# A graph network on one core: three projections between two passes over edges, one after the other or interleaved

## The chip, the core and the metric

The kernel runs on 1 core of one Trainium2 chip. The metric is the device time of one execution in microseconds (us). The engines are TensorE (PE, with its weight loads PEld), VectorE (DVE), ScalarE (ACT), GpSimd (POOL) and SyncE (SP, which issues most of the plain DMAs). Each has its own queue of instructions, worked off in order; they wait for each other on semaphores.

## The reference

Four graph layers work on x, 3125 nodes by 256 features in f32, with 50000 edges. Each is x = x + layer(relu(layernorm(x))). The change lies at the end of layer 1 and the start of layer 2:

```python
# layer 1, from its second convolution on (h: 3125 x 512, after the first Gelu)
y = gcn_conv(h, edge_index, W2, b2)          # D^-1/2 (A + I) D^-1/2 (h @ W2) + b2
y = layer_norm(gelu(y), gamma2, beta2)       # over 512 features
y = y @ Wm2 + bm2                            # 512 -> 256
z = x_copy @ Ws + bs + y
...
x = x + z
h = relu(layernorm(x))                       # over 256 features
# layer 2, its first convolution
h = x @ W                                    # 256 -> 256, then summed over edges with edge weights
```

## The kernel before, in words

The 3125 nodes are 25 tiles of 125 partitions. A convolution is a pass over edges (`sum_over_edges`, L944): GpSimd gathers 128 rows of a DRAM table per step by an indirect DMA (L902), TensorE multiplies them with a 0/1 selector (L969), VectorE adds the sum to a tile's row (L1003); there are 416 such steps in a pass. Between passes stand projections. `project` (L1030) is one block of instructions for all engines, with a barrier at its end. For each tile a feeding engine writes `tile_in`, TensorE turns it (128 x 125 transposes into PSUM, L1058), an engine copies the turned tile to `xt` in SBUF, TensorE multiplies it by the weights (L1070), and a finishing engine reads the product from PSUM. `tile_in`, `xt`, the turned bank and the product bank have two halves, used in turn; TensorE's queue is turn(t), multiply(t-1) and so on, in loops over pairs of tiles.

The changed stretch has three such blocks behind the pass over `table2`:

- `l1q` (L1373): VectorE scales a tile of `acc` by `dis1` (L1114), TensorE turns four blocks, VectorE copies (L1101), TensorE multiplies by `w2` (4 products of 512 columns, L1070) and adds `b2` by a product of one row of ones (L1073), ScalarE takes Gelu from PSUM into `acc` (L1374), VectorE takes statistics (L1144).
- `l1o` (L1376): a layer norm over the statistics of all 25 tiles comes first: VectorE's small operations (`norm_vector`, L484), ScalarE's Sqrt (`norm_root`, L513), VectorE's reciprocal and product. Then ScalarE applies it (L1119, Identity) into `tile_in`, TensorE turns and multiplies by `wm2` (256 columns), VectorE adds to `x` (L1202) and takes the statistics of `x`.
- `l2a` (L1379): again the norm of all 25 tiles first, then ScalarE applies it with Relu, TensorE turns two blocks and multiplies by `l2w1`, VectorE copies to `acc`, and SyncE stores each tile to `table3` (L1198).

An f32 transpose is recorded as one weight load and one matmul; an f32 product as two weight loads and two matmuls, called half-passes below. Behind `l2a` the pass over `table3` (L1381) adds into `acc`, and the block after it (L1386 to L1454), whose code is written out for all 25 tiles, reads `acc` in `bias` (L1417).

Of the kernel before, what the change touches and what calls it, by code (L numbers as in the profile page):

```python
# [28 lines left out]
ALU = mybir.AluOpType  # L29
ACT = mybir.ActivationFunctionType  # L30
# [4 lines left out]
D = 256  # L35
H = 512
P = 125
TILES = NODES // P
# [16 lines left out]
EPS = 1e-5  # L55
# [83 lines left out]


def gnn(nc, x_in, src_in, dst_in, ew_in, L0_W, L0_b, g1, be1, g2, be2, Wm1, bm1, W1, b1, W2, b2, Wm2, bm2,
        Ws, bs, L2_W1, L2_b1, L2_W2, L2_b2, L3_Ws, L3_Wt, L3_wa, L3_Wfc, L3_bfc, out):
    ctx = ExitStack()
    with ctx:
# [3 lines left out]
        def sem(name):  # L148
            return ctx.enter_context(nc.semaphore(name))
# [4 lines left out]
        bank = [ctx.enter_context(nc.psum_tensor(f"bank{i}", [128, 512], F32)) for i in range(8)]  # L154
# [5 lines left out]
        table3 = dram("table3", (NODES, D))  # L160
# [69 lines left out]
        def node_rows(table, t, lo, hi):  # L230
            return at(by_tile(table), t, lo, hi)
# [798 lines left out]
        def project(name, src, kt, w, n, bias, finish, on_scalar, aug=None, scale=None, store=None,  # L1030
# [14 lines left out]
                stored = sem(f"{name}_stored")  # L1045
            if touch is not None:
                touched = sem(f"{name}_touched")
            if norm is not None:
                own, seen, rooted = (sem(f"{name}_{s}") for s in ("own", "seen", "rooted"))
            copy = nc.vector if on_scalar else nc.scalar  # L1050
            with nc.Block() as block:
# [149 lines left out]
        def add_to_x(t, o):  # L1201
            return nc.vector.tensor_tensor(at(x, t, 0, D), o, at(x, t, 0, D), ALU.add)  # L1202
# [155 lines left out]
        with nc.Block() as block:  # L1358
            @block.vector
            def _(dve):  # L1360
# [25 lines left out]
        with nc.Block() as block:  # L1386
# [493 lines left out]
```

## Time and profile before

| what | us |
|---|---|
| median of 3 runs (4817.85 to 4824.64) | 4824.32 |
| the profiled execution | 4816.87 |
| its span, first to last instruction | 4815.1 |
| TensorE busy in the span | 4297.3 (89%) |
| VectorE busy | 3252.8 (68%) |
| ScalarE busy | 1537.6 (32%) |
| GpSimd busy | 3113.9 (65%) |

Busy times of TensorE overlap, since matmuls are pipelined and their ends are modelled; distances between starts are the safer reading. The granted clock is TensorE's, 1.00 being 2.4 GHz and 0.50 being 1.2 GHz. In a timeline row the bracket gives the idle time of that engine ahead of the instruction and what ended it; a group "x8" is eight instructions merged, whose duration is that of all. "Issue" is idle time in which the engine waited for nothing that the profile shows.

### The profile page before, as it was taken

To read this page: it belongs to the slowest core of one execution; us is meant where nothing else is said; L and a number is where in the kernel's file an instruction comes from. 1 tells how busy PE (TensorE), PEld (TensorE's weight loads), DVE (VectorE), ACT (ScalarE), POOL (GpSimd) and SP (SyncE) were. 2 spreads that over 40 slices of the span, in tenths; PEclk is the share of its full clock that TensorE was granted. 3 is DMA by queue.
4 is the path that set the end of the run, shared out by engine and by line. 5 is a ranking of instruction groups with operands and counts; after the bars stand their busy time and mean duration, and the time that the engine had idled before them with its cause. 6 is when DMAs were issued, how large, how long until landed. Compare 5 with 4: busy or idle time off the path is not lost. (4 is left out here: it accounts for less than half of the span.)

```text
span 4815.1 us, 83930 instructions
## 1 busy us (share of the span) xinstructions
PE 4297.3 (89%) x14285; PEld 2481.0 (52%) x14286; DVE 3252.8 (68%) x9216; ACT 1537.6 (32%) x5801; POOL 3113.9 (65%) x3148
## 2 busy tenths in 40 slices
PE   4998999939999988889978889798888999889997
PEld 2665655516555422223553334333336888768775
DVE  7676999958888567775345555655544666468886
ACT  4432322222232100000220000100016777667775
POOL 2886777727777367773037776677745777457775
PEclk9999999969999999999975565655569999999998
DMA  3101333323333267773023333333323333267775
GB/s 97 14 2 16 102 103 102 103 66 103 103 103 103 82 183 209 210 210 109 0 78 105 105 105 96 99 105 105 105 72 115 104 105 104 78 171 203 205 205 173
DMA packets 204723, 536.56 MB, mean 111 GB/s; under 512 B 57249, under 2 KB 78812, under 8 KB 204533
## 3 DMA queue, kind: packets, MB, share of 16 engines
q0 software_dynamic: 173600, 493.12, 36.3%
q1 hardware_dynamic: 28238, 41.30, 2.7%
q10 hardware_dynamic: 2820, 1.43, 0.1%
q8 instruction: 22, 0.36, 0.0%
q14 instruction: 43, 0.35, 0.0%
HBM read 502.01 MB, written 33.39 MB: 111 GB/s over the span
## 5 line engine op out<-in xcount | busy, mean ns | idle before, releaser
L902 POOL DMA_INDIRECT G<-table,stage x2080 | 1999.7, 961 | 1103.7 <-issue 631.5
L969 PE MATMUL bank<-G,sel 128*125 128x256 f32 (+2 forms) x4160 | 1916.4, 554 | 219.6 <-DMA G<-table,stage 117.4
L969 PEld LDWEIGHTS bank<-G,sel 128*125 128x125 f32 x4160 | 790.2, 230 | 1452.9 <-DVE sel L916 596.6
L1003 DVE TENSOR_TENSOR acc<-bank,acc 125x258 f32 (+2 forms) x1248 | 638.6, 512 | 425.7 <-PE bank L969 383.3
L1224 PE MATMUL bank<-G,acc 125*128 125x416 f32 x1600 | 701.4, 519 | 86.8 <-ACT acc L1260 84.3
L874 ACT ACTIVATE stage<-src_idx 128x4 int32 (+1 forms) x416 | 82.6, 201 | 1503.8 <-PE bank L969 1464.3
L902 POOL DMA_INDIRECT G<-table_src,stage x416 | 408.5, 982 | 198.6 <-issue 101.5
L1260 ACT ACTIVATE acc<-acc,G 125x128 f32<-125x128 f32 x800 | 281.3, 391 | 723.2 <-DVE acc L1234 710.3
L902 POOL DMA_INDIRECT G<-table_pt,stage x416 | 402.3, 967 | 127.8 <-issue 113.6
L596 POOL DMA_INDIRECT records_s<-acc x225 | 301.4, 1340 | 149.9 <-issue 149.9
L1538 DVE SCALAR_TENSOR_TENSOR G<-bank,wa_b 128x258 f32<-128x258 f32 x624 | 263.9, 423 | 195.3 <-PE bank L1522 190.9
L1224 PEld LDWEIGHTS bank<-G,acc 125*128 125x128 f32 x1600 | 296.4, 191 | 155.1 <-ACT acc L1260 89.4
L1522 PE MATMUL bank<-G,ident 128*128 128x258 f32 x1248 | 376.0, 382 | 0.0
L1242 DVE TENSOR_SCALAR G<-iota_n,G 125x416 f32<-125x416 f32 x800 | 365.7, 457 | 0.0
L1005 DVE SCALAR_TENSOR_TENSOR x<-bank,small,x 125x256 f32 x416 | 201.3, 484 | 206.6 <-PE bank L969 180.8
L1519 PE MATMUL bank<-acc 125*128 x832 | 278.7, 417 | 18.8 <-DVE G L1538 9.7
L916 DVE TENSOR_SCALAR sel<-iota_n,dst_loc,ew 128x125 f32<-128x125 f32 x832 | 285.3, 344 | 6.4 <-issue 3.3
L914 DVE TENSOR_SCALAR sel<-iota_n,dst_loc 128x125 f32<-128x125 f32 x832 | 260.6, 314 | 36.0 <-PEq L529 36.0
L1519 PE MATMUL bank<-hbuf,acc 125*128 x832 | 258.7, 392 | 9.0 <-DVE G L1538 6.0
L1522 PEld LDWEIGHTS bank<-G,ident 128*128 128x128 f32 x1248 | 238.7, 191 | 35.7
L1775 PE MATMUL bank<-G,acc 128*125 128x256 f32 x832 | 254.8, 388 | 0.3 <-DVE x L1824 0.3
L1504 PE MATMUL bank<-ident,acc 128*125 128x128 f32 x832 | 226.9, 273 | 8.7 <-DVE acc L1499 8.7
(283 smaller groups left out, 5578.6 us busy)
## 6 DMA issues: line engine op xcount, KB each, us to landing
G<-table,stage POOLq DMA_INDIRECT x2080, 2.8
G<-table_pt,stage POOLq DMA_INDIRECT x416, 2.8
G<-table_src,stage POOLq DMA_INDIRECT x416, 3.8
table<-acc SPq DMA_DIRECT2D x25, 250.0 KB
table<-acc SPq DMA_DIRECT2D x50, 125.0 KB
records_s<-acc POOLq DMA_INDIRECT x225, 2.7
table<-acc SPq DMA_DIRECT2D x5, 629.9 KB
table_pt<-hbuf SPq DMA_DIRECT2D x25, 126.0 KB
```

Source lines behind the costliest of these rows:

```text
L596: pool.indirect_dma_start(records_s, bass.IndirectOffsetOnAxis(ap=adr_s[:, c:c + 1], axis=0), rec_in_s[:, c, :], None).then_inc(sent[h], 16)
L902: pool.indirect_dma_start(gathered(width, r), None, table, bass.IndirectOffsetOnAxis(ap=stage[:, r:r + 1], axis=0))\
L914: return nc.vector.tensor_scalar(sel[:, r % NSEL, :], iota_n[:, 0:P], col(local, c, 1, 128), None, ALU.is_equal)
L916: return nc.vector.tensor_scalar(sel[:, r % NSEL, :], iota_n[:, 0:P], col(local, c, 1, 128), col(weight, c, 1, 128), ALU.is_equal, ALU.mult)
L969: nc.tensor.matmul(bank[r % NPS][0:P, 0:width], sel[:, r % NSEL, :], gathered(width, r), start=True, stop=True).then_inc(summed, 1)
L1003: nc.vector.tensor_tensor(row, summed_in, row, ALU.add).then_inc(added, 1)
L1224: nc.tensor.matmul(bank[into][:, 0:CHUNKS], aside_part[:, r % 8, :], aside_chunk[:, r % 4, :], start=isinstance(j, int) and j == 0, stop=i ...
L1242: nc.vector.tensor_scalar(aside_chunk[:, r % 4, :], iota_n[0:P, :], col(chunk_d, j), None, ALU.is_equal)\
L1260: nc.scalar.activation(aside_part[:, r % 8, :], aside_hot[:, r % 8, :], ACT.Copy, scale=col(values, j))\
L1519: last = nc.tensor.matmul(bank[r % NPS][:, 0:WPT], turned_sel[r % NPS], at(own_rows, tile, 0, WPT), start=True, stop=not on_pe)
L1522: last = nc.tensor.matmul(bank[r % NPS][:, 0:WPT], ident[:, :], gathered(width, r, 0, WPT), start=False, stop=True)
L1538: nc.vector.scalar_tensor_tensor(z, bank[r % NPS][:, 0:WPT] if on_pe else z, 0.0, wa_b[:, :], ALU.max, ALU.mult, accum_out=escore[:, c:c + ...
```

## The change

The three blocks become one, `settle`, written out tile by tile. Each engine goes through steps u and in each step does its parts for tiles that lie behind u by a fixed lag: the tile of `l1q` is turned at lag 0 and multiplied at lag 1, that of `l1o` at 10 and 11, that of `l2a` at 18 and 19. The layer norms are computed for five tiles at a time (`BUNCH`): VectorE's `view`, ScalarE's `root`, VectorE's `norm`. `b2` is spread over the partitions once by a product at the start, copied by ScalarE to `b2_all`, and added by VectorE's `z`, which also scales by `dis1` while it reads the product from PSUM; TensorE turns `acc` directly. Gelu then works in place in `acc`. The products of `l1q` keep two banks for turning and two for the product; the streams of `l1o` and `l2a` have one of each (banks 4 to 7). The result of `l2a` goes to `sums2`, a view of `hbuf`, instead of `acc`; the pass over `table3` adds there, and `bias` reads there. `copy_o`, `copy_l` and `apply_l` are written like `copy_q` and `apply_o`, `turn_l` like `turn_o`.

```diff
@@ -1045,7 +1045,7 @@
-            if norm is not None:
+            if norm is not None and not normed:
                 own, seen, rooted = (sem(f"{name}_{s}") for s in ("own", "seen", "rooted"))
...
@@ -1370,15 +1370,218 @@
         sum_over_edges(table2, H, biases=(bs_r[0:1, :], bm2_r[0:1, :]))
-        project("l1q", acc, 4, w2, H, b2_r,
-                lambda t, o: nc.scalar.activation(at(acc, t, 0, H), o, ACT.Gelu), on_scalar=True,
-                scale=dis1, stats_of=(acc, H))
-        project("l1o", acc, 4, wm2, D, None, add_to_x, on_scalar=False, stats_of=(x, D), norm=ACT.Identity)
-
-
-        project("l2a", x, 2, l2w1, D, None, lambda t, o: nc.vector.tensor_copy(at(acc, t, 0, D), o), on_scalar=False,
-                norm=ACT.Relu, norm_scale=dis2, store=(table3, acc, D))
-        sum_over_edges(table3, D, weight=ew, biases=(l2b2_r[0:1, :],))
+        sums2 = hflat[:, 0:TILES * D].rearrange("p (a b) -> p a b", a=TILES)
+
+        def settle():
+            BUNCH = 5
+            LATER, LAST = 10, 18
...
+            xt_o = flat[:, 2 * H:4 * H].rearrange("p (a b) -> p a b", a=2)
+            in_l = flat[0:P, 4 * H:5 * H].rearrange("p (a b) -> p a b", a=2)
+            xt_l = flat[:, 5 * H:6 * H].rearrange("p (a b) -> p a b", a=2)
+            b2_all = flat[0:P, 6 * H:7 * H]
+            rstd_l, nmr_l = small[0:P, 5, :], small[0:P, 6, :]
+
+            def steps(parts):
+
+                for u in range(TILES + LAST + 2):
+                    for lag, part in parts:
+                        if 0 <= u - lag < TILES:
+                            part(u - lag)
+
+            with nc.Block() as block:
+                @block.tensor
+                def _(pe):
+                    nc.tensor.matmul(bank[7][0:P, :], ones[0:1, 0:P], b2_r[0:1, :], start=True, stop=True).then_inc(b2_spread, 1)
+
+                    def turn_q(t):
+                        wait_if(pe, copied, t + (base - 1))
+                        for k in range(4):
+                            last = nc.tensor.transpose(bank[t % 2][:, k * P:(k + 1) * P], at(acc, t, 128 * k, 128 * (k + 1)),
+                                                       ident[0:P, 0:P])
+                        last.then_inc(turned, 1)
+
+                    def multiply_q(t):
+                        pe.wait_ge(copied, t + (base + 1))
+                        wait_if(pe, finished, t + (base - 1))
+                        for k in range(4):
+                            last = nc.tensor.matmul(bank[2 + t % 2][0:P, :], xt[:, t % 2, k * P:(k + 1) * P], w2[:, k, :],
+                                                    start=(k == 0), stop=(k == 3))
+                        last.then_inc(multiplied, 1)
+
+                    def turn_o(t):
+                        pe.wait_ge(o_fed, t + 1)
+                        wait_if(pe, o_copied, t)
+                        for k in range(4):
+                            last = nc.tensor.transpose(bank[4][:, k * P:(k + 1) * P], tile_in[0:P, t % 2, 128 * k:128 * (k + 1)],
+                                                       ident[0:P, 0:P])
+                        last.then_inc(o_turned, 1)
+
+                    def multiply_o(t):
+                        pe.wait_ge(o_copied, t + 1)
+                        wait_if(pe, x_added, t)
+                        for k in range(4):
+                            last = nc.tensor.matmul(bank[5][0:P, 0:D], xt_o[:, t % 2, k * P:(k + 1) * P], wm2[:, k, :],
+                                                    start=(k == 0), stop=(k == 3))
+                        last.then_inc(o_multiplied, 1)
+
...
+                    def multiply_l(t):
+                        pe.wait_ge(l_copied, t + 1)
+                        if t == 0:
+                            pe.wait_ge(b2_kept, 1)
+                        wait_if(pe, l_kept, t)
+                        for k in range(2):
+                            last = nc.tensor.matmul(bank[7][0:P, 0:D], xt_l[:, t % 2, k * P:(k + 1) * P], l2w1[:, k, :],
+                                                    start=(k == 0), stop=(k == 1))
+                        last.then_inc(l_multiplied, 1)
+                    steps(((0, turn_q), (1, multiply_q), (LATER, turn_o), (LATER + 1, multiply_o), (LAST, turn_l),
+                           (LAST + 1, multiply_l)))
+
+                @block.scalar
+                def _(act):
+                    act.wait_ge(b2_spread, 1)
+                    nc.scalar.activation(b2_all, bank[7][0:P, :], ACT.Copy).then_inc(b2_kept, 1)
+
+                    def copy_q(t):
+                        act.wait_ge(turned, t + (base + 1))
+                        wait_if(act, multiplied, t + (base - 1))
+                        nc.scalar.activation(xt[:, t % 2, 0:4 * P], bank[t % 2][:, 0:4 * P], ACT.Copy).then_inc(copied, 1)
+
+                    def gelu(t):
+                        act.wait_ge(finished, t + (base + 1))
+                        nc.scalar.activation(at(acc, t, 0, H), at(acc, t, 0, H), ACT.Gelu).then_inc(ready, 1)
+
+                    def apply_o(t):
+                        act.wait_ge(o_normed, t // BUNCH + 1)
+                        wait_if(act, o_turned, t - 1)
+                        nc.scalar.activation(tile_in[0:P, t % 2, 0:H], at(acc, t, 0, H), ACT.Identity,
+                                             bias=col(nmr, t), scale=col(rstd, t)).then_inc(o_fed, 1)
+
...
+                    def root(t, rstd_, viewed, rooted):
+                        if t % BUNCH == BUNCH - 1:
+                            r = rstd_[:, t + 1 - BUNCH:t + 1]
+                            act.wait_ge(viewed, t // BUNCH + 1)
+                            nc.scalar.activation(r, r, ACT.Sqrt).then_inc(rooted, 1)
...
+                    steps(((0, copy_q), (4, root_o), (LATER + 2, root_l), (2, gelu), (LATER - 1, apply_o), (LATER, copy_o),
+                           (LAST - 1, apply_l), (LAST, copy_l)))
+
...
+                    def link(*made):
+                        for ins in made:
+                            done[0] += 1
+                            ins.then_inc(own, 1)
+                        dve.wait_ge(own, done[0])
+
+                    def view(t, width, rstd_, nmr_, viewed):
+                        if t % BUNCH == BUNCH - 1:
+                            a, b = t + 1 - BUNCH, t + 1
+                            low, high = stats[0:P, a:b, 1], stats[0:P, a:b, 4]
+                            r, m, avg = rstd_[:, a:b], nmr_[:, a:b], mean[:, a:b]
+                            link(nc.vector.tensor_tensor(m, low, high, ALU.subtract),
+                                 nc.vector.tensor_tensor(r, stats[0:P, a:b, 2], stats[0:P, a:b, 5], ALU.add),
+                                 nc.vector.tensor_tensor(avg, low, high, ALU.add))
+                            link(nc.vector.scalar_tensor_tensor(m, m, 0.25, m, ALU.mult, ALU.mult),
+                                 nc.vector.tensor_scalar(r, r, 1.0 / width, EPS, ALU.mult, ALU.add))
+                            link(nc.vector.tensor_tensor(r, r, m, ALU.add))
+                            nc.vector.tensor_scalar(m, avg, -0.5, None, ALU.mult).then_inc(viewed, 1)
+
+                    def norm(t, rstd_, nmr_, scale, rooted, normed):
+                        if t % BUNCH == BUNCH - 1:
+                            a, b = t + 1 - BUNCH, t + 1
+                            r, m = rstd_[:, a:b], nmr_[:, a:b]
+                            dve.wait_ge(rooted, t // BUNCH + 1)
+                            link(nc.vector.reciprocal(r, r))
+                            if scale is not None:
+                                link(nc.vector.tensor_tensor(r, r, scale[:, a:b], ALU.mult))
+                            nc.vector.tensor_tensor(m, m, r, ALU.mult).then_inc(normed, 1)
+
+                    def z(t):
+                        if t == 0:
+                            dve.wait_ge(b2_kept, 1)
+                        dve.wait_ge(multiplied, t + (base + 1))
+                        nc.vector.scalar_tensor_tensor(at(acc, t, 0, H), bank[2 + t % 2][0:P, :], col(dis1, t), b2_all,
+                                                       ALU.mult, ALU.add).then_inc(finished, 1)
+
+                    def stats_o(t):
+                        dve.wait_ge(ready, t + (base + 1))
+                        ins = nc.vector.bn_stats(at(stats, t, 0, 6), at(acc, t, 0, H))
+                        link(ins)
+                        view(t, H, rstd, nmr, o_viewed)
+
+                    def add_o(t):
+                        dve.wait_ge(o_multiplied, t + 1)
+                        add_to_x(t, bank[5][0:P, 0:D]).then_inc(x_added, 1)
+                        dve.wait_ge(x_added, t + 1)
+                        ins = nc.vector.bn_stats(at(stats, t, 0, 6), at(x, t, 0, D))
+                        link(ins)
+                        view(t, D, rstd_l, nmr_l, l_viewed)
+
...
+                    steps(((4, norm_o), (LATER + 2, norm_l), (1, z), (3, stats_o), (LATER + 1, add_o), (LAST + 1, keep_l)))
+
+                @block.sync
+                def _(sp):
+                    for t in range(TILES):
+                        sp.wait_ge(l_kept, t + 1)
+                        sp.dma_start(node_rows(table3, t, 0, D), at(sums2, t, 0, D)).then_inc(l_stored, 16)
+                    sp.wait_ge(l_stored, 16 * TILES)
+        settle()
+        sum_over_edges(table3, D, weight=ew, dest=sums2, biases=(l2b2_r[0:1, :],))
 
         b_spread, biased, bent, bent_turned, bent_copied, mid_multiplied, mid_done, mid_stored = (sem(f"mid_{s}") for s in (
             "spread", "biased", "bent", "turned", "copied", "multiplied", "done", "stored"))
@@ -1416,7 +1619,7 @@
 
                 def bias(t):
                     wait_if(dve, bent_turned, t - 3)
-                    nc.vector.scalar_tensor_tensor(bent_in[t % 4], at(acc, t, 0, D), col(dis2, t), bank[7][0:P, 0:D],
+                    nc.vector.scalar_tensor_tensor(bent_in[t % 4], at(sums2, t, 0, D), col(dis2, t), bank[7][0:P, 0:D],
```

## Rows read from the trace of the kernel before

**Rows 1.** Busy tenths of TensorE in 40 equal slices of the span

```profile
PE   4998999939999988889978889798888999889997
```

**Rows 2.** Windows: start:end length, each engine's busy time and count, clock, DMA, GB/s

```profile
2236.00:2361.00 125.00, 124.56 (x340) 50.78 (x338) 38.38 (x68) 14.73 (x25) 0.00 (x0) 1.00 0.00 0
...
2364.00:2372.00 8.00, 6.28 (x21) 5.05 (x22) 0.66 (x3) 3.98 (x6) 0.00 (x0) 0.50 0.00 0
2372.00:2423.00 51.00, 51.00 (x282) 44.26 (x280) 17.43 (x46) 28.16 (x44) 0.00 (x0) 1.00 0.00 0
...
2500.00:2990.00 490.00, 436.10 (x784) 182.43 (x784) 268.49 (x781) 19.52 (x95) 369.71 (x391) 0.56 0.36 105
```

**Rows 3.** Timeline of l1q: start, us, engine, line, instruction, idle before it

```profile
2254.58 0.65 PE L1058 MATMUL bank<-ident,tile_in 125*128 125x125 f32 x4
...
2255.93 0.19 PEld L1070 LDWEIGHTS bank<-w,G 128*125 128x125 f32 x1 [0.24 <-issue]
...
2258.59 1.12 PE L1073 MATMUL bank<-b_r,ones 1*125 1x512 f32 x2
2259.64 0.41 PEld L1058 LDWEIGHTS bank<-ident,tile_in 125*128 125x128 f32 x4 [0.76 <-issue]
```

**Rows 4.** Timeline of l1o, and of the block behind the next pass

```profile
2395.30 0.59 PE L1058 MATMUL bank<-ident,tile_in 125*128 125x125 f32 x4
...
2397.46 0.59 PE L1058 MATMUL bank<-ident,tile_in 125*128 125x125 f32 x4
...
3005.50 0.38 PE L1396 MATMUL bank<-ident,tile_in 125*128 125x125 f32 x2
...
3006.59 0.38 PE L1396 MATMUL bank<-ident,tile_in 125*128 125x125 f32 x2
```

**Rows 5.** Timeline where l1q and where l1o begin

```profile
2234.72 3.70 PE L1070 MATMUL bank<-w,G 128*125 128x512 f32 x8 [0.74 <-DVE G L1101]
...
2362.19 1.28 ACT L515 ACT_TABLE_LOAD   x1 [0.99 <-PEq L1051]
...
2363.48 0.23 ACT L515 ACTIVATE small<-small 125x25 f32<-125x25 f32 x1
...
2365.18 1.93 PE L1058 MATMUL bank<-ident,tile_in 125*128 125x125 f32 x8 [4.62 <-ACT tile_in L1119]
```

**Rows 6.** Groups by line and shape: busy us, mean ns of one, idle before

```profile
L1119 ACT ACTIVATE tile_in<-acc,small 125x512 f32 x20 | 16.3, 813 | 20.2 <-PE bank L1058 20.2
L1103 ACT ACTIVATE G<-bank 128x500 f32<-128x500 f32 x25 | 14.2, 567 | 2.4 <-PE bank L1058 2.4
L1144 DVE BATCH_NORM_STATS2 stats<-acc x20 | 13.7, 683 | 0.0
...
L1119 ACT ACTIVATE tile_in<-x,small 125x256 f32 x20 | 12.0, 600 | 11.1 <-PE bank L1058 11.1
...
L1202 DVE TENSOR_TENSOR x<-bank,x 125x256 f32 x22 | 9.3, 424 | 30.9 <-PE bank L1070 30.9
...
L1003 DVE TENSOR_TENSOR acc<-bank,acc 125x512 f32 x416 | 287.6, 691 | 123.7 <-PE bank L969 98.2 <-issue 20.1
...
L1005 DVE SCALAR_TENSOR_TENSOR x<-bank,small,x 125x256 f32 x416 | 201.3, 484 | 206.6 <-PE bank L969 180.8 <-issue 24.3
```

**Rows 7.** Timeline of l1o's start, and from its end to the next pass

```profile
2367.65 3.78 PE L1070 MATMUL bank<-wm,G 128*125 128x256 f32 x8 [0.54 <-ACT G L1103]
...
2419.48 3.62 PE L1070 MATMUL bank<-wm,G 128*125 128x256 f32 x16
...
2427.22 1.17 PE L1058 MATMUL bank<-ident,tile_in 125*128 125x125 f32 x4 [4.12 <-ACT tile_in L1119]
...
2460.29 1.89 PE L1070 MATMUL bank<-l2w,G 128*125 128x256 f32 x8
...
2467.56 1.18 PE L934 MATMUL bank<-l2b_r,ones 1*125 1x256 f32 x2 [5.38 <-PEq L1051]
```

**Rows 8.** Waits in the pass over table3, 2500 to 2900: us, times, longest

```profile
POOL G L902 <- issue: 97.5, 320, 0.3
```

More of the change, by code:

```diff
@@ L1381, in gnn, with turn_l, copy_o, apply_l @@
-        sum_over_edges(table3, D, weight=ew, biases=(l2b2_r[0:1, :],))
+        sums2 = hflat[:, 0:TILES * D].rearrange("p (a b) -> p a b", a=TILES)
+        def settle():
+            BUNCH = 5
+            LATER, LAST = 10, 18
+            base = projected[0]
+            projected[0] += TILES
+            o_normed, o_fed, o_turned, o_copied, o_multiplied, x_added = (sem(f"settle_o_{s}") for s in (
+                "normed", "fed", "turned", "copied", "multiplied", "added"))
+            l_normed, l_fed, l_turned, l_copied, l_multiplied, l_kept, l_stored = (sem(f"settle_l_{s}") for s in (
+                "normed", "fed", "turned", "copied", "multiplied", "kept", "stored"))
+            b2_spread, b2_kept, own = sem("settle_b2_spread"), sem("settle_b2_kept"), sem("settle_own")
+            o_viewed, o_rooted, l_viewed, l_rooted = (sem(f"settle_{s}") for s in (
+                "o_viewed", "o_rooted", "l_viewed", "l_rooted"))
+            xt_o = flat[:, 2 * H:4 * H].rearrange("p (a b) -> p a b", a=2)
[39 more added lines that the diff above has]
+                        last.then_inc(o_multiplied, 1)
+                    def turn_l(t):
+                        pe.wait_ge(l_fed, t + 1)
+                        wait_if(pe, l_copied, t)
+                        for k in range(2):
+                            last = nc.tensor.transpose(bank[6][:, k * P:(k + 1) * P], in_l[:, t % 2, 128 * k:128 * (k + 1)],
+                                                       ident[0:P, 0:P])
+                        last.then_inc(l_turned, 1)
+                    def multiply_l(t):
[3 more added lines that the diff above has]
+                        wait_if(pe, l_kept, t)
+                        for k in range(2):
+                            last = nc.tensor.matmul(bank[7][0:P, 0:D], xt_l[:, t % 2, k * P:(k + 1) * P], l2w1[:, k, :],
[19 more added lines that the diff above has]
+                                             bias=col(nmr, t), scale=col(rstd, t)).then_inc(o_fed, 1)
+                    def copy_o(t):
+                        act.wait_ge(o_turned, t + 1)
+                        wait_if(act, o_multiplied, t - 1)
+                        nc.scalar.activation(xt_o[:, t % 2, 0:4 * P], bank[4][:, 0:4 * P], ACT.Copy).then_inc(o_copied, 1)
+                    def apply_l(t):
+                        act.wait_ge(l_normed, t // BUNCH + 1)
+                        wait_if(act, l_turned, t - 1)
+                        nc.scalar.activation(in_l[:, t % 2, :], at(x, t, 0, D), ACT.Relu,
+                                             bias=col(nmr_l, t), scale=col(rstd_l, t)).then_inc(l_fed, 1)
+                    def copy_l(t):
+                        act.wait_ge(l_turned, t + 1)
+                        wait_if(act, l_multiplied, t - 1)
+                        nc.scalar.activation(xt_l[:, t % 2, 0:2 * P], bank[6][:, 0:2 * P], ACT.Copy).then_inc(l_copied, 1)
+                    def root(t, rstd_, viewed, rooted):
[3 more added lines that the diff above has]
+                            nc.scalar.activation(r, r, ACT.Sqrt).then_inc(rooted, 1)
+                    def root_o(t):
+                        root(t, rstd, o_viewed, o_rooted)
+                    def root_l(t):
+                        root(t, rstd_l, l_viewed, l_rooted)
+                    steps(((0, copy_q), (4, root_o), (LATER + 2, root_l), (2, gelu), (LATER - 1, apply_o), (LATER, copy_o),
+                           (LAST - 1, apply_l), (LAST, copy_l)))
+                @block.vector
+                def _(dve):
+                    done = [0]
+                    def link(*made):
[42 more added lines that the diff above has]
+                        view(t, D, rstd_l, nmr_l, l_viewed)
+                    def norm_o(t):
+                        norm(t, rstd, nmr, None, o_rooted, o_normed)
+                    def norm_l(t):
+                        norm(t, rstd_l, nmr_l, dis2, l_rooted, l_normed)
+                    def keep_l(t):
+                        dve.wait_ge(l_multiplied, t + 1)
+                        nc.vector.tensor_copy(at(sums2, t, 0, D), bank[7][0:P, 0:D]).then_inc(l_kept, 1)
+                    steps(((4, norm_o), (LATER + 2, norm_l), (1, z), (3, stats_o), (LATER + 1, add_o), (LAST + 1, keep_l)))
[5 more added lines that the diff above has]
+                    sp.wait_ge(l_stored, 16 * TILES)
```

## The prediction

> **What bounds the kernel now.** I read the slices of the page first, then the windows around the changed stretch, the timeline of its three blocks, the groups by line, and last the waits of the pass behind it. The changed stretch runs from 2234.72 to 2462.18 us, three blocks called l1q, l1o and l2a here. The slices [rows 1] show a busy TensorE there (8, 9 and 9 tenths in the slices 18 to 20 of 40, counted from 0), and the windows [rows 2] say at which clock: in l1q it is busy 124.56 of 125.00 us at a granted clock of 1.00 (2.4 GHz), in the body of l1o 51.00 of 51.00, but in the 8 us where l1o begins 6.28 at 0.50 (1.2 GHz), after 4.62 us without a matmul [rows 5]. VectorE is busy 38.38 us of l1q's 125 and ScalarE 14.73. So the stage is TensorE's own work, plus two heads in which TensorE waits for a layer norm over all 25 tiles and then restarts slowly. The next pass over edges does not hang on TensorE: GpSimd issues 320 gathers in 400 us, one in 1.25, and each time stands idle 0.3 for its own issue only [rows 8], at a clock of 0.56 that leaves TensorE 436 of 490 us busy [rows 2].
>
> **TensorE's work in one tile.** In l1q the transposes of one tile start at 2254.58 and those of the next at 2259.64, 5.06 us [rows 3]. The weight loads inside the 512-wide product come every 0.43 us (0.19 and an idle 0.24), eight half-passes are 8 x 0.43 = 3.43. The bias product, one row deep, runs from 2258.59 to the next transposes at 2259.64: 1.05 us, and the weight load behind it stood idle for 0.76 us where the others stood 0.24, so it costs its neighbours something too. In l1o a tile takes 2397.46 - 2395.30 = 2.16 us and holds four transposes and eight half-passes of 256 columns [rows 4]. At half of 0.43 these are 8 x 0.215 = 1.72, which leaves 0.43 for four transposes. The block behind the next pass, written out tile by tile without a loop, does two transposes and four half-passes in 3006.59 - 3005.50 = 1.09 us [rows 4], the same columns at the same price. A tile of l1q without its bias is then 3.43 + 0.43 = 3.86, and the bias is worth 5.06 - 3.86 = 1.20 us (1.05 if its neighbours gain nothing). The merged tile costs 3.86 + 2.16 + 1.08 = 7.10 us of TensorE, 177 for 25.
>
> **What goes.** The first product of l1q starts at 2234.72 [rows 5] and the last one of l2a ends at 2460.29 + 1.89 = 2462.18 [rows 7]: 227.5 us. (a) Bias: 25 x 1.20 = 30.0. (b) Head of l1o: TensorE idle 4.62 us before 2365.18 [rows 5]; from there to 2423.10 (2419.48 + 3.62 [rows 7]) it needs 57.9 us for 25 x 2.16 = 54.0, so 3.9 more for the slow clock and the first hand-overs. (c) Head of l2a: idle 4.12 before 2427.22 [rows 7], then 34.96 us for 25 x 1.08 = 27.0, so 8.0 more, from the start and from a loop in which ScalarE feeds, copies and feeds again. Together 30.0 + 4.6 + 3.9 + 4.1 + 8.0 = 50.6 us.
>
> **What comes, and what hides it.** Start: in l1q the first product waits for a scaling by VectorE, two tiles' transposes (0.86) and then still 0.74 for a copy [rows 5]; now it waits for the spread of b2 (1.12, as the bias in [rows 3]) and two copies by ScalarE, the b2 bank and the first turned tile (0.57 each [rows 6]): 2.3 us against 1.6 and the scaling. Bounds -0.5 and +1; I take 0. ScalarE per tile: three copies of at most 0.57, applications 0.81 and 0.60, and a Gelu that now reads SBUF, at most the 0.81 of the application of that width [rows 6]: 3.9 us. Gelu and Sqrt each need their own table: the load before the Sqrt took 1.28 us and the Sqrt 0.23 [rows 5]. Sqrt now comes ten times, and by the order of steps seven of them stand between two Gelus and one more behind the last Gelu: 15 loads against one. So ScalarE has 25 x 3.9 + 15 x 1.28 + 10 x 0.23 = 119 us of work under TensorE's 177. In the worst step (copy, load, Sqrt, load, Gelu, the rest) it has 3.9 + 2.8 = 6.7 against 7.10, and a whole step lies between a copy and the product that reads it. I take 0; without that cover the loads cost up to 15 x 1.28 = 19.2. That Identity and Relu run on Gelu's table is shown nowhere: if not, two loads more in each of 18 steps, 46 us, still bring ScalarE only to 165. VectorE per tile: z between 0.69 (a 512-wide addition from PSUM) and 0.75 (that plus the 0.06 by which a third operand costs more at 256: 484 against 424), statistics 0.68 and about 0.42, the addition to x 0.42, the copy to sums2 the same [rows 6], 2.7 us; each of ten bunch norms adds a chain that with ScalarE's root is no longer than the head of l2a, 4.12 [rows 7]: 25 x 2.7 + 10 x 4.1 = 109 us of 177. Behind its waits stand z and the copies; for z TensorE has two banks, for the copies a step. At 0.
>
> The Trainium skill speaks against this order: "ScalarE: Activation LUTs", section "Table sets: the hidden batching unit", says to do all activations of one table set before those of another, and its section "What ACT_TABLE_LOAD costs" prices a switch at 2.66 us, drain included, by an estimate from that page 15 x 2.66 = 40 us of ScalarE's time here. The trace agrees on the 1283 ns of the load itself; behind it the Sqrt starts as the load ends [rows 5]. If all of it reached TensorE the time would be 4778 + 40 = 4818 by that page's price.
>
> Between groups: TensorE changes 150 times between the six groups of a step. [Rows 4] show products and transposes alternating at their bare price in two blocks; with the waits of three streams I allow 0 to 0.05 us each, 0 to 7 us, and take 1.7, nearer to the rows. Tail: the last seven tiles of the third stream run alone, at l2a's mean of 34.96/25 = 1.4 us at worst instead of 1.08, 2.2 us; and the last norm, again no longer than that head of 4.12, stands against three queued steps of 1.1: 0.8 us. Bounds 0 and 3.0; that mean holds the slow start of l2a, so I take 2.5 for both. The stores of table3 stay one per tile behind its copy, and the idle 5.38 us before the next block's first matmul [rows 7] stays. The next pass adds into sums2 instead of acc: VectorE is busy there 268 us for 391 gathers [rows 2], 0.69 each under GpSimd's 1.25. At 0.
>
> **Sum.** -50.6 + 1.7 + 2.5 = -46.4 us. The profiled execution took 4816.87 us, 1.8 around a span of 4815.1, so it would take 4770; the median of the three runs shown is 4824.32, 7.5 us above it, and gives 4778, which I forecast.
>
> **Rivals.** *A: part of ScalarE's switches and of the hand-overs lands on TensorE.* Place: the single banks 4 to 7, whose copies stand behind loads and Gelu in ScalarE's queue. For it: ScalarE's worst step is within 0.4 us of TensorE's. Against: the step of slack. With all 15 loads exposed 4778 + 19 = 4797; range 4788 to 4809. *B, the other side: lockstep at the bunches.* VectorE waits at the head of a step for ScalarE's root, the root waits for VectorE's chain, and z, Gelu and the copies stand behind both. If TensorE ran dry there as it does ahead of l1o and l2a, each of ten roots would cost an idle 4.4 us (4.62, 4.12) and a restart at 0.50 (6.28 us busy [rows 2], half of it lost, 3.1): 75 us, 4778 + 75 = 4853. It is slower than before from 46.4/10 = 4.6 us per root on. Against: TensorE has 3.9 to 7.1 us of other work queued per step. *C: the streams don't overlap in effect,* each tile's copies being waited for. The starts show those waits: 0.74 in l1q [rows 5], 0.54 in l1o [rows 7], which I take for the third stream as well, 25 x 1.82 = 45.5 us: 4823, no change. Against: each copy and its product lie a step apart in the queue.
>
> **How the numbers follow.** Forecast 0.76 (4764 to 4788: the bias at 1.05, 0 to 7 us between groups, both values of the time before), A 0.12, C 0.05, B 0.07. The range for 8 in 10 is 4762 to 4802, which takes in the likelier half of A. About 0.2% (9.6 us) is what a measurement of this kernel can tell from no change: faster 0.76 + 0.12 = 0.88, same 0.05, slower 0.07.
>
> **What would show it.** Right: one stretch of some 180 us with TensorE's clock at 1.00 throughout and busy 0.97 or more; one tile's transposes 7.1 to 7.3 us apart in the middle; 15 table loads in it, with hardly any idle time of TensorE put down to a ScalarE copy; no bias product but the one at the start. Wrong: TensorE idle at every fifth tile or clock windows of 0.50 inside the stage (B), hand-over waits in every tile (C), or another spacing of the gathers in the next pass.

## The result, and the profile after

The changed kernel takes 4772.61 us in the median of four runs (4771.72 to 4781.07), the kernel before 4821.68 beside it: a ratio of 0.9902, 95% interval 0.9886 to 0.9918, some 40 to 55 us less. The forecast was 4778 in a range of 4762 to 4802. Its sign, its mechanism and its two large terms, the bias and the heads, held. Three small terms missed, and ScalarE's cover failed in one place; these misses partly cancel, so that the sum is nearer than its small terms are, which is luck.

The profiled execution of the changed kernel, 4781.07 us, is the slowest of its four. Its pass over `table2`, ahead of the change, ended 8.9 us later than in the profile of before; in another profile of the same code (*changed_again*) it ended 0.7 us later than before's, so that is not the change. So the stage itself is compared here: from the first product of `w2` to the end of the last product of `l2w1`, and from there (the exit) to the first matmul of the next pass. Before it is 227.46 and 5.38 us [rows 5, 7]. After, the first product starts at 2243.59, the last ends at 2426.88 + 1.10 = 2427.98 and the next pass starts at 2431.47: 184.39 and 3.49. That is 43.1 + 1.9 = 45.0 us less, where the sum said 46.4. From that matmul to the end of the span both profiles take 2347.5 us (the other runs 2345.0 to 2351.7), so nothing behind the exit makes a difference between them.

Slices of the page of the changed kernel, TensorE's busy tenths in 40 parts of the span. Counted from 0, the slices 18 to 20, in which the stage lies, are 8, 9, 7 here and 9, 9, 7 in [rows 1] (the prediction's 8, 9, 9 are the slices 17 to 19). A slice of some 120 us is too coarse to show the change:

```profile
PE   4999999939999988888979999788978999889997
```

Windows of the changed kernel, in the columns of [rows 2]: start:end length, busy us of PE, PEld, DVE, ACT, POOL with counts, granted clock, DMA share, GB/s.

```profile
2243.59:2427.98 184.39, 179.07 (x742) 116.49 (x742) 77.76 (x219) 101.10 (x174) 0.00 (x0) 1.00 0.06 17
...
2280.00:2330.00 50.00, 50.00 (x199) 30.88 (x198) 21.85 (x60) 28.55 (x44) 0.00 (x0) 1.00 0.00 0
2330.00:2380.00 50.00, 50.00 (x212) 33.02 (x211) 21.17 (x55) 29.22 (x51) 0.00 (x0) 1.00 0.05 16
2380.00:2400.00 20.00, 18.79 (x105) 16.04 (x104) 11.91 (x49) 16.16 (x30) 0.00 (x0) 1.00 0.11 34
2400.00:2416.00 16.00, 14.87 (x82) 12.66 (x80) 7.64 (x25) 8.89 (x20) 0.00 (x0) 1.00 0.14 43
2416.00:2424.00 8.00, 6.03 (x30) 4.33 (x28) 2.12 (x5) 3.84 (x9) 0.00 (x0) 1.00 0.24 75
```

The reader is to see a clock of 1.00 in every window, where l1o began at 0.50 [rows 2], and a TensorE with no idle time at all from 2280 to 2380, where first two and from about 2330 on all three streams run. It is busy 179.07 of 184.39 us (0.97; before, 216.03 of 227.46). What idle time there is lies behind 2380, when the first stream has run out. The timeline of TensorE in the middle (start, us, engine, line, instruction, idle before it), answering to [rows 3, 4]:

```profile
2337.84 0.59 PE L1414 MATMUL bank<-ident,acc 125*128 125x125 f32 x4
2338.27 3.60 PE L1422 MATMUL bank<-w,G 128*125 128x512 f32 x8
2341.70 0.59 PE L1430 MATMUL bank<-ident,tile_in 125*128 125x125 f32 x4
2342.13 1.89 PE L1438 MATMUL bank<-wm,G 128*125 128x256 f32 x8
2343.86 0.38 PE L1446 MATMUL bank<-ident,G 125*128 125x125 f32 x2
2344.08 1.03 PE L1456 MATMUL bank<-l2w,G 128*125 128x256 f32 x4
2344.94 0.59 PE L1414 MATMUL bank<-ident,acc 125*128 125x125 f32 x4
```

A step is 2344.94 - 2337.84 = 7.10 us, the predicted price to the last digit, with no idle time at any of its six changes of group (at each, the next start comes before the recorded end). All that TensorE waited for inside the stage is in its waits, 2242 to 2435 (who waits <- for whom: us in total, times, longest):

```profile
PE bank L1456 <- DVE hbuf L1574: 4.1, 8, 1.1
...
PE bank L1430 <- ACT G L1485: 1.2, 1, 1.2
PE bank L1422 <- ACT G L1470: 0.2, 1, 0.2
```

Groups of the stage by line and shape, in the columns of [rows 6]:

```profile
L1479 ACT ACTIVATE tile_in<-acc,small 125x512 f32<-125x512 f32 x25 | 20.1, 802 | 0.0
L1549 DVE SCALAR_TENSOR_TENSOR acc<-bank,small,G 125x512 f32<-125x512 f32 x25 | 18.8, 750 | 63.9 <-PE bank L1422 63.9
...
L1474 ACT ACTIVATE acc<-acc 125x512 f32<-125x512 f32 x25 | 15.6, 624 | 0.1
...
L1502 ACT ACT_TABLE_LOAD x8 | 10.3, 1283 | 0.1
...
L1474 ACT ACT_TABLE_LOAD x7 | 9.0, 1283 | 0.1
...
L1409 PE MATMUL bank<-b_r,ones 1*125 1x512 f32 x2 | 1.1, 624 | 1.2 <-PEq L956 1.2
```

There are 8 + 7 = 15 table loads, as the prediction counted them from the order of steps, and one bias product (its two half-passes). ScalarE is busy 101 us and VectorE 78 under TensorE's 179.

The next pass was forecast unchanged, and is: its gathers show the same idle time as in [rows 8], 320 in 400 us.

```profile
POOL G L902 <- issue: 97.5, 320, 0.3
```

### The profile page after: what moved, and what is told of

It is laid out like the page before. It is cut to its first block and busy times, and to the rows that moved or that the text cites. A ratio compares the mean times of both kernels' runs of the same rounds, so it can differ in the third digit from the quotient of the medians.

```text
span 4779.0 us, 83154 instructions
## 1 busy us (share of the span) xinstructions
PE 4268.3 (89%) x14237; PEld 2470.4 (52%) x14238; DVE 3257.4 (68%) x9269; ACT 1570.9 (33%) x5849; POOL 3115.3 (65%) x3148
## 5 line engine op out<-in xcount | busy, mean ns | idle before, releaser
L1003 DVE TENSOR_TENSOR acc<-bank,acc 125x258 f32 (+1 forms) x832 | 462.0, 555 | 195.8 <-PE bank L969 173.6
L1003 DVE TENSOR_TENSOR hbuf<-bank,hbuf 125x256 f32 x416 | 176.5, 424 | 228.4 <-PE bank L969 203.2
```

The costliest lines, as they stand in the source:

```text
L1003: nc.vector.tensor_tensor(row, summed_in, row, ALU.add).then_inc(added, 1)
```

## The experiments

Each kernel is compared by its stage and its exit. In 8 of the 13 profiled executions the stage began at a granted clock of about 0.6 and its first product took longer than 3.70 us; that shift is taken off in the table's third column, since it is in the rows (how it was found is told under *changed_again*). Times are medians of so many runs; the last column but one is stage and exit against before's 232.84.

| kernel | stage | without the slow start | exit | sum against before | time (runs), before beside it |
|---|---|---|---|---|---|
| before | 227.46 | 227.46 | 5.38 | 0 | |
| changed kernel | 184.39 | 184.39 | 3.49 | -45.0 | 4772.61 (4), 4821.68 |
| bias_out | 199.40 | 197.70 | 5.36 | -29.8 | 4796.56 (4), 4826.74 |
| bias_back | 216.00 | 214.30 | 3.49 | -15.1 | 4810.29 (10), 4826.74 |
| streams_apart | 221.59 | 221.59 | 3.50 | -7.8 | 4819.51 (10), 4826.74 |
| apart_whole_norm | 222.63 | 220.93 | 3.50 | -8.4 | 4815.30 (10), 4826.74 |
| no_switch | 184.68 | 182.98 | 3.49 | -46.4 | 4777.29 (1), 4824.02 |
| norm_each_tile | 185.70 | 185.70 | 3.47 | -43.7 | 4779.72 (1), 4824.02 |
| two_banks | 181.21 | 179.29 | 5.08 | -48.5 | 4771.44 (1), 4824.02 |
| shorter_lags | 184.05 | 182.35 | 3.49 | -47.0 | 4780.61 (1), 4824.02 |
| changed_again | 186.51 | 184.39 | 3.48 | -45.0 | 4781.62 (4), 4827.06 |
| two_queues | 179.31 | 179.31 | 5.99 | -47.5 | 4776.46 (4), 4827.06 |
| tighter | 180.36 | 178.66 | 4.90 | -49.3 | 4777.50 (4), 4827.06 |

**What the bias alone is worth** (*bias_out*: the kernel before, without the bias product; it leaves `b2` out of the sum).

```diff
-        project("l1q", acc, 4, w2, H, b2_r,
+        project("l1q", acc, 4, w2, H, None,
```

> The kernel before with the one-row bias product of its first projection left out (b2 is not added). Theory (TensorE's work bounds that block, the bias costs 1.20 us per tile with what its neighbours lose): the first block is 30 us shorter and the time 4821.7 - 30 = 4792. If only the bias product's own 1.05 us go: 4795. Rival (the block's pace is set by the round of turn, copy and product, the bias lies beside it): the same time, within 5 us.

Measured: ratio 0.9944 (0.9927 to 0.9960), stage 227.46 - 197.70 = 29.8 us shorter. The timeline of l1q shows tiles 3.87 us apart, where they were 5.06 [rows 3]:

```profile
2281.27 0.59 PE L1058 MATMUL bank<-ident,tile_in 125*128 125x125 f32 x4
2281.70 3.60 PE L1070 MATMUL bank<-w,G 128*125 128x512 f32 x8
2285.14 0.59 PE L1058 MATMUL bank<-ident,tile_in 125*128 125x125 f32 x4
```

So 1.19 us a tile, not the 1.05 that the bias product itself occupies: its neighbours' idle time counts. The heads stay in this run: idle 4.61 and 4.13 us ahead of l1o and l2a.

**The same from the other side** (*bias_back*: the changed kernel, with a bias product in each tile again; `b2` is then in the sum twice).

```diff
-                                                    start=(k == 0), stop=(k == 3))
+                                                    start=(k == 0), stop=False)
+                        last = nc.tensor.matmul(bank[2 + t % 2][0:P, :], ones[0:1, 0:P], b2_r[0:1, :], start=False, stop=True)
```

> The changed kernel with the one-row product of b2 put back into each product of the first stream (b2 is then in the sum a second time). Theory (TensorE bounds the merged block without slack): 25 x 1.20 = 30 us more, 4772.6 + 30 = 4803, the middle tiles 8.3 us apart instead of 7.10. Rival (hand-overs leave TensorE slack that would take it up): under 15 us more.

Measured: ratio 0.9968 (0.9959 to 0.9978), stage 214.30 - 184.39 = 29.9 us longer, and a middle tile takes 8.30 us in place of 7.10. The bias costs the same inside the interleaved block as outside it: TensorE has no slack there that would take it up.

**The interleaving alone** (*streams_apart*: the three streams one after the other in the same block, the second and third still with one bank for turning and one for the product).

```diff
-            LATER, LAST = 10, 18
+            LATER, LAST = 30, 58
```

> The changed kernel with lags 30 and 58 instead of 10 and 18, so that the three streams run one after the other inside the one block; norms still of five tiles, b2 still by VectorE. Theory (interleaving hides the hand-overs of streams that have one turned bank and one product bank): the last stream alone takes 1.71 us a tile instead of 1.08, as the tail of the changed kernel shows, 17 tiles more of it, 11 us; the second alone takes its eight half-passes, 0.28, 0.42 and 0.15 = 2.57 instead of 2.16, 10 us; together 21, 4794. Rival (the gain is the bias and the early norms alone, interleaving adds nothing): 4773.

Measured: ratio 0.9987 (0.9977 to 0.9996), stage 37.2 us longer, not 21. The tiles cost what was expected, 2.64 us in the second stream and 1.71 in the third (2.57 and 1.71 expected). The expectation missed the heads: with norms of five tiles I had thought them gone, and they came back. TensorE's timeline at the second stream's start, windows behind the start of the second and of the third stream, and TensorE's waits:

```profile
2337.62 1.10 PE L1430 MATMUL bank<-ident,tile_in 125*128 125x125 f32 x4 [4.95 <-ACT tile_in L1479]
```

```profile
2337.60:2345.00 7.40, 6.43 (x22) 4.98 (x23) 0.85 (x2) 3.87 (x7) 0.00 (x0) 0.59 0.00 0
...
2412.00:2425.00 13.00, 9.99 (x36) 6.98 (x37) 2.64 (x8) 7.00 (x17) 0.00 (x0) 0.74 0.13 41
```

```profile
PE bank L1456 <- DVE hbuf L1574: 9.5, 24, 0.6
PE bank L1438 <- DVE x L1202: 5.4, 20, 0.7
...
PE bank L1430 <- ACT G L1485: 4.6, 5, 1.0
```

The first application stands behind the last Gelu and its root in ScalarE's queue, so TensorE is idle 4.95 us and restarts at a clock of 0.59; the third stream does the same (2.8 us, then 0.74). A stream alone feels its single product bank in nearly every tile, for a copy or an addition of VectorE. And four of the five waits for a ScalarE copy (L1485), 0.95 us each, stand behind the root of a bunch: that is rival B's wait, seen where a stream runs alone. The lag of 30 places the first application behind the last root; no run starts the second stream directly behind the first with its application ahead of that root, so what the order of the queues alone would save is not shown.

**The grouping alone** (*apart_whole_norm*: as streams_apart, with norms over all 25 tiles).

```diff
-            BUNCH = 5
-            LATER, LAST = 10, 18
+            BUNCH = 25
+            LATER, LAST = 30, 58
```

> As the kernel with the streams apart, and the layer norms over all 25 tiles at once instead of five. Theory (a head costs an idle 4.1 to 4.6 us and a restart at the half clock of about 3): 13 to 15 us above the kernel with the streams apart, about 4808, with windows of clock 0.50 behind each head. Rival (the heads are hidden once no barrier stands between the streams): no more than 3 us above it.

Measured: ratio 0.9980 (0.9970 to 0.9989), stage 220.93 against 221.59: nothing gained by groups of five as long as the streams run apart. The 13 to 15 us more did not come, since streams_apart has its heads too. With the norm over all tiles they are longer, idle 5.8 and 3.9 us against 4.95 and 2.8, and the four waits of 0.95 behind a bunch's root are gone, which about cancels. In these runs the groups earn something only where they let the second stream start while the first runs.

**What the table switches cost** (*no_switch*: a plain copy in place of the root, which needs no table load; it leaves the square root out of the norms).

```diff
-                            nc.scalar.activation(r, r, ACT.Sqrt).then_inc(rooted, 1)
+                            nc.scalar.activation(r, r, ACT.Copy).then_inc(rooted, 1)
```

> The changed kernel with a plain copy where its layer norms take the square root (the norms are then wrong), so that ScalarE loads no table in the block. Theory (the 15 loads lie under TensorE's work): the block stays at 184.4 us from its first product to its last, less at most the 1.2 us of the one wait for a ScalarE copy. Rival (the loads reach TensorE): up to 15 x 1.28 = 19 us less.

Measured: no table load in the stage, 182.98 against 184.39, 1.4 us less, and of TensorE's waits from the first product on, only the one of 1.2 us for ScalarE's copy is gone. So in this one execution the other 14 loads cost nothing that can be seen beyond 0.2 us.

**Lockstep at the bunches** (*norm_each_tile*: a norm in every tile, 50 roots in place of ten).

```diff
-            BUNCH = 5
+            BUNCH = 1
```

> The changed kernel with layer norms of one tile instead of five: 50 roots and, as a Gelu follows in 23 steps, 47 table loads instead of 15. Theory (a step of slack, ScalarE then has 89 + 60 + 10 = 160 us of work under 177): 0 to 8 us more than 184.4. Rival (loads and the chains between VectorE and ScalarE reach TensorE): 32 more loads x 1.28 = 41 us more, and with 40 more roots at 4.6 us each up to 180.

Measured: stage 185.70, 1.3 us more, with 47 loads (groups by line, ScalarE):

```profile
L1502 ACT ACT_TABLE_LOAD x24 | 30.8, 1283 | 0.4
L1474 ACT ACT_TABLE_LOAD x23 | 29.5, 1283 | 0.4
```

Forty more roots and 32 more loads, 41 us of ScalarE's time, cost TensorE 1.3 us. At 1.28 us a switch it would have been 41 us, at 4.6 a root some 184.

**The tail** (*two_banks*: in the third stream's tail the turned and product banks that the first stream has freed are used in turn).

```diff
+            FREE = 8
+            def turned_l(t):
+                return bank[6] if t < FREE else bank[t % 2]
+            def made_l(t):
+                return bank[7] if t < FREE else bank[2 + t % 2]
...
-                        wait_if(pe, l_kept, t)
+                        if t == FREE:
+                            pe.wait_ge(finished, base + TILES)
+                        wait_if(pe, l_kept, t if t <= FREE else t - 1)
```

> The changed kernel whose third stream uses the four banks of the first stream in turn once that has ended (tiles 8 to 24), two for turning and two for the product. Theory (in the tail a tile takes 1.71 us because product, copy and next product share one bank): the last tiles come 1.1 to 1.3 us apart, the block is 4 us shorter, 180; the end may give back up to 1.9, as stores that come every 1.3 us land later. Rival (ScalarE's feed and copy set the tail): under 1 us.

Measured: the tail's products come 1.08 us apart, the stage is 5.1 us shorter, and the exit 1.6 us longer. Timelines of the tail, first of the changed kernel, then of two_banks:

```profile
2413.40 0.38 PE L1446 MATMUL bank<-ident,G 125*128 125x125 f32 x2
2414.92 1.10 PE L1456 MATMUL bank<-l2w,G 128*125 128x256 f32 x4 [1.14 <-DVE hbuf L1574]
...
2420.04 1.10 PE L1456 MATMUL bank<-l2w,G 128*125 128x256 f32 x4 [0.40 <-DVE hbuf L1574]
...
2421.75 1.10 PE L1456 MATMUL bank<-l2w,G 128*125 128x256 f32 x4 [0.39 <-DVE hbuf L1574]
...
2426.88 1.10 PE L1456 MATMUL bank<-l2w,G 128*125 128x256 f32 x4 [0.61 <-DVE hbuf L1574]
2431.47 0.66 PE L934 MATMUL bank<-l2b_r,ones 1*125 1x256 f32 x2 [3.49 <-PEq L1406]
```

```profile
2412.60 1.03 PE L1467 MATMUL bank<-l2w,G 128*125 128x256 f32 x4
...
2413.68 1.03 PE L1467 MATMUL bank<-l2w,G 128*125 128x256 f32 x4
```

With one product bank a product waits for the copy of the one ahead, 1.71 us a tile; with two of each bank those waits (L1456 above) are gone, and a tile costs its columns. What the faster tail triggers is a later landing of the last store. SyncE's waits show it, of before, of the changed kernel and of two_banks, in this order:

```profile
SPq L1051 <- DMA table<-acc: 3.8, 1, 3.8
```

```profile
SPq L1406 <- DMA table<-hbuf: 2.3, 1, 2.3
```

```profile
SPq L1413 <- DMA table<-hbuf: 3.9, 1, 3.9
```

**Less slack** (*shorter_lags*: the second and third stream start earlier, so the tail is shorter).

```diff
-            LATER, LAST = 10, 18
+            LATER, LAST = 9, 16
```

> The changed kernel with lags 9 and 16 instead of 10 and 18: a norm is read in the step that makes it, and the tail is a tile shorter. Theory (a step of slack is more than the norm needs): 0 to 2 us less than 184.4. Rival (lockstep at the bunches, hidden so far by that one step): more than 2 us per bunch, 10 us and over.

Measured: stage 182.35, 2.0 us less, with no waits in the middle; TensorE's waits for the product bank are 6 in place of 8, and the wait of 1.2 us for ScalarE's copy, where the first stream runs out, is gone. The slack was larger than needed.

**Once more** (*changed_again*: the changed kernel itself, timed a second time). No edit.

> The changed kernel itself, on the chip of the two variants beside it. Theory: its block again 184.4 us from first to last product and 3.5 to the next pass, 0.990 of the kernel before. Rival (the block moves with the chip): another block length by more than 1 us.

Measured: ratio 0.9910 (0.9894 to 0.9927), which holds the first result. The stage was 2.1 us longer than expected, in the same code. Its first product shows where (timeline, and the window behind its start):

```profile
2236.22 5.82 PE L1422 MATMUL bank<-w,G 128*125 128x512 f32 x8
```

```profile
2236.22:2241.22 5.00, 5.00 (x8) 2.21 (x8) 0.00 (x0) 0.59 (x1) 0.00 (x0) 0.57 0.00 0
```

In the first profile of the same code this product took 3.70 us at a clock of 1.00, and the second product started 3.96 us after the first; here it starts 6.08 after. The difference, 2.12, is the whole miss: 186.51 - 2.12 = 184.39. The same shift, 1.70 to 2.12 us, is taken off in the table wherever the first product took 5.39 us or more.

**The exit** (*two_queues*: two_banks, with four of the last stores issued by ScalarE's queue).

```diff
+            def on_act(t):
+                return t >= 16 and t % 2 == 1
...
+                    def store_l(t):
+                        if on_act(t):
+                            act.wait_ge(l_kept, t + 1)
+                            act.dma_start(node_rows(table3, t, 0, D), at(sums2, t, 0, D)).then_inc(l_stored, 16)
```

> The changed kernel with the two banks in turn for tiles 8 to 24 of the third stream, and the stores of its tiles 17, 19, 21 and 23 issued by ScalarE's queue instead of SyncE's. Theory (125 KB stores that come every 1.08 us pile up in one queue, so the last lands 1.6 us later): block 181.2 us, then 3.5 instead of 5.1 to the next pass, 3.2 us in all under the changed kernel. Rival (they pile up in the DMA engines that all queues share): still 5.1, 1.6 us in all.

Measured: exit 5.99, longer than two_banks' 5.08, and SyncE's last wait for a store is 4.8 us where it was 3.9. The theory of one queue as the limit falls. What sets the landing stays open. A late issue on ScalarE is not it: its last store goes out at 2419.64, 0.04 us behind the end of the copy that it stores:

```profile
2419.18 0.42 DVE L1593 COPY hbuf<-bank 125x256 f32<-125x256 f32 x1 [0.66 <-PE bank L1470]
2419.64 0.27 ACTq L1527 DMA_DIRECT2D table<-hbuf  x1
```

A pile-up behind the queues fits but is not shown, as *tighter* below, with the same two queues and the same issue right behind the copy, waits 3.7. SyncE's last wait, of two_queues and of tighter:

```profile
SPq L1416 <- DMA table<-hbuf: 4.8, 1, 4.8
```

```profile
SPq L1416 <- DMA table<-hbuf: 3.7, 1, 3.7
```

**All of it together** (*tighter*: two_queues with lags of 9 and 16).

```diff
-            LATER, LAST = 10, 18
-            FREE = 8
+            LATER, LAST = 9, 16
+            FREE = 10
```

> As the one with two queues, and lags of 9 and 16 instead of 10 and 18. Theory: one tile less in the tail, which runs at TensorE's pace by now, so hardly more: block 180 to 181.5 us, 3.2 to 4 us in all under the changed kernel, 0.9893 to 0.9895 of the kernel before. Rival (the norm is read too early for it): block over 183.

Measured: ratio 0.9901 (0.9885 to 0.9918) beside changed_again's 0.9910 (0.9894 to 0.9927) on the same chip. Its stage (178.66, where 180 to 181.5 was expected) and exit are together 4.3 us shorter in the trace and its median is 4.1 lower, but the intervals overlap: that it beats the changed kernel is not shown.

## Why the prediction was right, and where it was not

**Bias, 30.0: right.** 29.8 taken out of before, 29.9 put back into the changed kernel. The 1.20 us, read from two distances instead of from the product's own 1.05, was the better choice.

**Heads, 4.6 + 3.9 + 4.1 + 8.0: right as what goes.** No window of the stage is below 1.00 and no tile waits for a norm, but for two waits (1.2 us under ScalarE's cover and 1.14 in the tail, below). Streams_apart and apart_whole_norm show that neither the single block nor the groups of five removes them by itself: putting the streams one after the other in the same block brought idle times of 4.95 and 2.8 us back, with clocks of 0.59 and 0.74 behind them. With the streams interleaved, other columns are queued while a norm is made.

**The start, 0: right.** From the end of the last addition of the pass to the first product are 2.67 us, before 2.68.

**ScalarE's cover, 0: right but for one place.** By the forecast ScalarE's work, its 15 loads with it, makes 119 us under TensorE's 177; it is 101 under 179, and VectorE's is 78 where 109 was forecast. Where a switch comes, the timeline of ScalarE reads:

```profile
2295.61 1.28 ACT L1502 ACT_TABLE_LOAD   x1
2296.91 0.21 ACT L1502 ACTIVATE small<-small 125x5 f32<-125x5 f32 x1
2297.13 1.28 ACT L1474 ACT_TABLE_LOAD   x1
2298.43 0.63 ACT L1474 ACTIVATE acc<-acc 125x512 f32<-125x512 f32 x1
```

2.82 us from the first load to Gelu. Where the first stream has run out and TensorE's step is 3.24 us (2.16 + 1.08) in place of 7.10, that no longer hides: behind the last of these pairs, at 2379.77, the copy of the second stream comes 1.2 us late at 2383.94. That is rival A's mechanism, once in fifteen loads, 1.2 us where A had 19. The forecast weighed the cover of the full step only, not that of the step without its first stream.

The Trainium skill ("ScalarE: Activation LUTs", "What ACT_TABLE_LOAD costs") prices a switch at 2.66 us, of which 1.28 are the load and the rest a drain. The trace agrees on the load, and shows no drain here: the Sqrt begins 0.02 us behind it. The Trainium skill's advice, on the same page, is to do all functions of one table together ("Table sets: the hidden batching unit"). Here that means whole norms and streams one after the other, and the runs price it: 13.3 us of stage by bias_out, with two banks for each stream, 36.5 by apart_whole_norm, with single banks. ScalarE, with 78 us to spare under TensorE, had no need of it.

**Between groups, 1.7: missed.** It was 0. The rows of two blocks with bare prices [rows 4] were the evidence; the allowance for three streams had none.

**Tail, 2.5: missed, at 6.0.** From 2413.40 the last eight products (seven by the forecast) took 14.6 us for some 8.6 us of columns. I had taken l2a's mean of 1.4 us a tile as the worst case; but l2a has two product banks and this stream one. A tile then costs its product until the copy can start, 1.14 us, the copy, 0.42, and 0.15 until TensorE goes on: 1.71. Seven times 0.63 more is 4.4, and 1.14 comes from the last norm, since the copy of one tile stands behind VectorE's chain (forecast 0.8); the remaining 0.4 is not broken down. The bound of 3.0 was no bound, because it was taken from a block with another number of buffers; two_banks takes the waits for the copy away and the products stand 1.08 us apart.

**Exit, 0: missed, at -1.9.** It pays back part of the tail: the last stores come 1.7 us apart instead of 1.3 in the mean, and the last one is landed 2.3 us after the wait for it began instead of 3.8, which is 1.5 of the 1.9. Two_banks, the fast tail, has 3.9 and an exit of 5.08.

**The sum.** Forecast -46.4; -1.7 between groups, +3.5 tail, +1.2 for the copy and +0.3 of small rest make the stage 3.3 longer than forecast, -1.9 at the exit: -45.0. The rows bear out the parts: 29.8 of it is the bias, and the 15.2 between bias_out and the changed kernel is the heads' 20.6 less what the tail, the copy and the rest cost, with the exit's 1.9. The two medians are 49 us apart; the interval, 40 to 55, holds both. That 4778 lies 5 us above the median of 4772.61 is in part the median of before, 4824.32 when the forecast was made and 4821.68 beside the result.

**The rivals.** C is out by the steps of 7.10 without idle time; B by norm_each_tile, where fifty roots cost 1.3 us in all against 4.6 needed per root of ten, though its wait shows where a stream runs alone (0.95 us, streams_apart); A came true for one load of fifteen.

## What to carry to other kernels

Stages that wait for each other's norm, each with a head of a few microseconds, can be run as one block in which TensorE has another stream's columns queued while a norm is made: here the interleaving paid, 13.3 us of stage against blocks with two banks for each stream and 37.2 against streams with single banks, and the grouping of norms only allowed it. Add up the other engines' work under TensorE's step for each number of streams that run, also for the end where only one is left: there the number of PSUM banks of that stream, not its columns, is the price of a tile. A bias product of one row is priced by the distance between tiles with and without it, and moved to an engine whose eviction reads the bank anyway.

## What the runs showed of the hardware that was not expected

- The same code began the stage at a granted clock of 1.00 in five profiled executions and of 0.57 to 0.66 over the first 5 us in eight, 1.7 to 2.1 us of difference, though TensorE's idle time ahead of it was the same (1.16 us before the b2 product in the changed kernel and in changed_again). Why is open. Whoever compares such stages to within 2 us has to look at that window first.
- Faster stores landed later: SyncE's last wait was 3.8 to 3.9 us with stores 1.08 to 1.3 us apart and 2.3 with 1.7 apart, and with a second issuing queue it was 4.8 and 3.7, one execution each. The Trainium skill ("DMA: Bandwidth & Descriptors", "Issuing engines are not separate DMA queues") says that DMAs of all issuing engines run on the same 16 engines, so that several of them save issue time only. The exits, 5.99 in two_queues and 4.90 in tighter beside 5.08 in two_banks, agree with it as far as they go, without showing what the landing waits for.
